# The roots of the first layer's router norms, made by ScalarE and VectorE instead of by GpSimd's power

### What does this kernel compute?

```python
def _layernorm(x, axis=-1, eps=1e-05):
    m = jnp.mean(x, axis=axis, keepdims=True)
    v = jnp.var(x, axis=axis, keepdims=True)
    return (x - m) / jnp.sqrt(v + eps)

x = x + attn_a(_layernorm(x))       # 16 sequences of 256, one head of 128
x = x + ffn(_layernorm(x))          # the norm whose root changes
x = x + attn_b(_layernorm(x))       # causal, 16 heads of 8
x = x + ffn(_layernorm(x))
...
# ffn, N = 4096 tokens, 8 experts, capacity 1280
logits = x @ router_w
combine, dispatch = _top2_gating(logits, capacity)
expert_in = jnp.einsum('nec,nh->ech', dispatch, x)
hmid = jax.nn.silu(jnp.einsum('ech,ehf->ecf', expert_in, w1) + b1[:, None, :])
expert_out = jnp.einsum('ecf,efh->ech', hmid, w2) + b2[:, None, :]
y = jnp.einsum('nec,ech->nh', combine, expert_out)
shared = jax.nn.silu(x @ sw1 + sb1) @ sw2 + sb2
out = y + SHARED_SCALE * shared
```

### What was edited?

For the first layer VectorE adds the epsilon to the four variances (`root[0]`), ScalarE takes the logarithm and then the exponential of minus half of it (`root[2]`), and VectorE makes one Newton step of three operations, which writes `rstd2`. GpSimd's `attn_a` then has all its ordinary roots of the attention first and the 64 dispatches behind them, with no router root between. The second layer keeps GpSimd's power.

```diff
             def rstd2_of(n):
...
-                pool.wait_ge(S.ln2_ve, n)
+                pool.wait_ge(S.ln2_ve, n - PAIRS)
...
             def attn_a():
-                for q in range(7):
+                for q in range(PAIRS):
                     rstd_of(q, q + 1)
-                rstd2_of(1)
-                rstd_of(7, 8)
-                rstd2_of(2)
-                done = 0
-                for i in range(2, PAIRS):
-                    upto = 4 + DISPATCHED * (i - 2)
-                    for k in range(done, upto):
-                        dispatch(0, k)
-                    done = upto
-                    rstd2_of(i + 1)
-                for k in range(done, 2 * NT):
+                for k in range(2 * NT):
                     dispatch(0, k)
...
+            def root2(n):
+
+                act.wait_ge(S.ln2_ve_dve, n + 1)
+                need(act, S.ln2_rstd, n)
+                act.activation(root[:, 1, :], root[:, 0, :], ACT.Ln).then_inc(S.ln2_log, 1)
+                act.wait_ge(S.ln2_log, n + 1)
+                act.activation(root[:, 2, :], root[:, 1, :], ACT.Exp, scale=-0.5).then_inc(S.ln2_root, 1)
+
             def attn_a_pair(i):
                 n = 2 * i
                 if valid(i):
                     p_copy(n)
+                if valid(i - 1):
+                    root2(i - 1)
                 if 0 <= n + 2 < SEQS:
                     g_copy(n + 2)
...
             def moe(l, start, upto):
                 last = PAIRS * (l + 1) - 1
                 for w in range(start, upto):
+                    if w == start and l == 0:
+                        root2(last)
                     silus(l, w)
...
             # VectorE, stats2_end
                 if n > PAIRS:
 
                     dve.wait_ge(S.ln2_nb, min(n - PAIRS, PAIRS - 2))
+                elif n > 0:
+
+                    dve.wait_ge(S.ln2_rstd, n)
                 for j in range(4):
                     a = dve.bn_aggr(mv2[:, j, :], st2[:, j, :])
                 a.then_inc(S.ln2_mv, 1)
+                if n < PAIRS:
+                    dve.wait_ge(S.ln2_mv, n + 1)
+                    dve.tensor_scalar(root[:, 0, :], mv2[:, :, 1], EPS, None, ALU.add).then_inc(S.ln2_ve_dve, 1)
+
+            def newton2(n):
+
+                v, r, t = root[:, 0, :], root[:, 2, :], root[:, 3, :]
+                dve.wait_ge(S.ln2_root, n + 1)
+                dve.tensor_tensor(t, v, r, ALU.mult).then_inc(S.ln2_newton, 1)
+                dve.wait_ge(S.ln2_newton, 2 * n + 1)
+                dve.scalar_tensor_tensor(out=t, in0=t, scalar=-0.5, in1=r, op0=ALU.mult, op1=ALU.mult).then_inc(S.ln2_newton, 1)
+                dve.wait_ge(S.ln2_newton, 2 * n + 2)
+                dve.scalar_tensor_tensor(out=rstd2[:, :], in0=t, scalar=1.5, in1=r, op0=ALU.add, op1=ALU.mult).then_inc(S.ln2_rstd, 1)
...
             # VectorE, attn_a_pair
                 if 0 <= n + 1 < SEQS:
                     maxes(n + 1)
+                if led:
+                    newton2(i - 1)
                 for j in range(PLACED):
...
             # VectorE, moe
                     if w == start:
+                        if l == 0:
+                            newton2(last)
                         for j in range(4):
                             norm_r(last, j)
```

More of the change, by code:

```diff
@@ L121, in build @@
         st = sb("st", [P, 4, 6]); mv = sb("mv", [P, NT, 2]); ve = sb("ve", [P, NT]); rstd = sb("rstd", [P, NT])
+        root = sb("root", [P, 4, 4])
         st2 = sb("st2", [P, 4, 6]); mv2 = sb("mv2", [P, 4, 2]); ve2 = sb("ve2", [P, 4]); rstd2 = sb("rstd2", [P, 4])
@@ L216, in build @@
         S.ln2_rstd = sem("ln2_rstd")
+        S.ln2_ve_dve = sem("ln2_ve_dve")
+        S.ln2_log = sem("ln2_log")
+        S.ln2_root = sem("ln2_root")
+        S.ln2_newton = sem("ln2_newton")
         S.ln_nb = sem("ln_nb")
```

### Where does the old version spend its time?

How to read it: one execution, slowest core, us unless ns; L and a number is a source line. 1 busy time by engine, 2 the same in 40 slices (tenths; PEclk the granted TensorE clock), 3 DMA queues, 4 the chain that set the end, 5 groups by cost and what they waited for, 6 DMA issues and landing times. The chain is left out here.

```text
span 876.5 us, 18726 instructions
## 1 busy us (share of the span) xinstructions
PE 773.0 (88%) x6472; PEld 694.7 (79%) x6472; DVE 490.4 (56%) x1626; ACT 440.4 (50%) x1071; POOL 429.1 (49%) x545
## 2 busy tenths in 40 slices
PE   5877575899999999799999999999968699999995
PEld 4766464899999998578787787777757699999994
DVE  4865472445444436777687777866635435444437
ACT  2533332344444443576767776776634244444455
POOL 4355565325555562144344665665664335555540
PEclk9998866999999999999999999999978799999999
DMA  7881101113332222422422342233010214323229
GB/s 269 313 319 34 36 32 45 58 47 100 118 101 84 81 86 89 140 74 90 128 74 73 107 123 99 78 93 100 17 39 27 65 53 119 103 80 104 81 68 243
DMA packets 78164, 87.42 MB, mean 100 GB/s; under 512 B 12744, under 2 KB 66602, under 8 KB 77944
## 3 DMA queue, kind: packets, MB, share of 16 engines
q1 hardware_dynamic: 67872, 68.60, 25.3%
q0 software_dynamic: 9216, 17.34, 5.8%
q10 hardware_dynamic: 984, 0.29, 0.1%
HBM read 48.59 MB, written 39.65 MB: 101 GB/s over the span
## 5 line engine op out<-in xcount | busy, mean ns | idle before, releaser
L1170 ACT ACTIVATE hT<-bank,bias_T 128x256 f32<-128x256 f32 x448 | 175.3, 475 | 238.8 <-PE bank L813 187.0
L545 POOL DMA_INDIRECT y_rows<-yo,row_cur x160 | 157.5, 985 | 161.4 <-DVE yo L1675 122.0
L1762 DVE TENSOR_REDUCE negp<-bank 128x2 f32<-128x512 f32 (+1 forms) x192 | 128.3, 688 | 70.1 <-PE bank L877 64.9
L834 PE MATMUL bank<-w_s,hT 128*128 128x128 f32 x1280 | 156.0, 275 | 1.1 <-ACT hT L1170 1.1
L530 POOL DMA_INDIRECT x_slots<-xr,slot_u x128 | 128.5, 1004 | 50.6 <-issue 33.4
L834 PEld LDWEIGHTS bank<-w_s,hT 128*128 128x128 f32 x1280 | 150.0, 192 | 1.3 <-ACT hT L1170 1.3
L813 PE MATMUL bank<-xT_hl,w_hl 128*128 128x256 f32 x960 | 135.1, 290 | 6.4 <-DVE xT_hl L1552 3.9
L581 POOL TENSOR_SCALAR_AFFINE_SELECT pt<-pt 128x512 f32<-128x512 f32 x128 | 79.4, 643 | 123.8 <-ACT pt L1230 123.6
L1230 ACT ACTIVATE pt<-bank 128x512 f32<-128x512 f32 x192 | 107.7, 596 | 60.7 <-PE bank L905 51.0
L813 PEld LDWEIGHTS bank<-xT_hl,w_hl 128*128 128x128 f32 x960 | 120.4, 191 | 8.3 <-issue 5.2
L1675 DVE TENSOR_TENSOR yo<-bank,b_b 128x256 f32<-128x256 f32 x80 | 33.9, 424 | 153.4 <-PE bank L834 115.5
(11 more groups left out here) (205 smaller groups left out, 1273.7 us busy)
## 6 DMA issues: line engine op xcount, KB each, us to landing
xg<-x_slots SPq DMA_DIRECT2D x80, 136.0 KB
w_s<-in_L_ffn_w SPq DMA_DIRECT2D x32, 256.0 KB
qk_rows<-qks SPq DMA_DIRECT2D x16, 512.0 KB, 3.9
bdk<-qk_rows SPq DMA_DIRECT2D x192, 32.0 KB
qc<-qk_rows SPq DMA_DIRECT2D x48, 128.0 KB
x_slots<-xg SPq DMA_DIRECT2D x1, 5440.0 KB, 21.4
y_rows<-xg SPq DMA_DIRECT2D x1, 4096.0 KB
bdk<-y_rows SPq DMA_DIRECT2D x1, 4096.0 KB, 13.4
```

Of the source, the lines that this page charges most:

```text
L545: pool.indirect_dma_start(y_rows, bass.IndirectOffsetOnAxis(ap=row_cur[:, g % ROWS, j:j + 1], axis=0), yo[:, g % RING, j, :], None, bounds ...
L834: m = pe.matmul(yb(w, l)[:, j * P:(j + 1) * P], hT[:, w % 2, f, j * P:(j + 1) * P], wt[:, f, :], start=(f == 0), stop=(f == FT - 1))
L1170: a = act.activation(hT[:, w % 2, f, :], HB[2 * (w % 2) + f // 2][:, (f % 2) * 256:(f % 2) * 256 + 256], ACT.Silu, bias=bias_T[:, b0 + f:b ...
L1762: dve.tensor_reduce(dst, AB[(g + k) % 2][:, :].rearrange("p (j k) -> p j k", j=heads), AX.X, ALU.max, negate=True).then_inc(S.amax_done, 1)
```

### How long did it take before?

| | |
|---|---|
| time, median of 3 runs | 884.27 us |
| time of the profiled execution | 878.28 us |
| its span in the profile | 876.5 us |
| PE busy | 773.0 us (88%) |
| DVE busy | 490.4 us (56%) |
| ACT busy | 440.4 us (50%) |
| POOL busy | 429.1 us (49%) |
| mean granted TensorE clock | 0.956 of full speed |
| power of the router's norms, L513, 8 in the first layer | 8.2 us, 1031 ns each |
| indirect DMAs of the first layer's rows, L530, 64 | 64.2 us, 1003 ns each |

### What happened to the run time?

New time over old: 1.008, so slower.

The changed kernel took 891.97 us (median of 23 executions, 884.83 to 897.51), the kernel before 884.83 us (median of 23, 879.24 to 890.04). The ratio is 1.008 with a 95% interval of 1.0056 to 1.0104: slower by about 7 us.

What follows compares the result with a forecast made beforehand. No engine full: a loop of waits between TensorE, VectorE and ScalarE bounds the first attention stage. With a shared table 5 + 1 - 2.7, about 3 to 4 us more; other delays make it 889 us, 8 in 10 between 879 and 903.

Steps and rivals of the forecast that it cites:

- the likeliest side: Whole kernel: slower by over 0.5% had chance 0.55, within 0.5% 0.28, faster by over 0.5% 0.17.
- GpSimd's power is hardly on the path, at most 2.7 us to gain: First attention stage: VectorE's norms waited for GpSimd's power only 2.7 us in all, so at most that is gained.
- The dispatches' end doesn't move for the roots taken from between them: GpSimd's dispatches: it had already waited 6.08 us for the last pair's slots, and the last eight follow those.
- the strongest way to the faster side: Earlier dispatches: less DMA traffic when the experts begin, last pair's slots earlier, 2.7 us of waits gone; 877 us.
- VectorE's four small operations cost about 5 us: VectorE in the loop: four operations about 1 us a pair, about 0.6 us reaching TensorE, some 5 us over 8 pairs.
- ScalarE's two small functions fit into its idle time: ScalarE, first attention stage: logarithm and exponential fit into its 3.20 us of idle time.
- Logarithm and exponential share a table, a little likelier than not: ScalarE's router root: one extra table load of 1.28 us is enough; held a little likelier.
- The likeliest case of the prediction: Shared table on ScalarE: sum about 3 to 4 us slower, drawn by other delays to 889 us.
- Without a shared table it is 2.6 us of loads and about 2.5 us a pair, some 17 us: ScalarE's root: two loads each, 2.6 us; norm some 2.5 us later in each of 7 pairs, about 17 us.
- the less likely case: ScalarE's logarithm and exponential don't share a table, so each root has two loads; about 17 us.
- the loop: First attention stage: pairs run through waits between TensorE, VectorE and ScalarE, with GpSimd hardly in it; added work lies there.

Runs made afterwards that it cites:

- The second couple of loads: Changed kernel with logarithm, exponential, logarithm, exponential in place of one of each, so four table loads a pair: 922.63 us, ratio 1.043 to the kernel before.

### Why was the prediction right and where its steps were wrong?

The kernel before took 884.83 us and the changed one 891.97 us, 0.8% more; 889 us had been forecast, with slower as the likeliest side. **The cause is the two table loads of ScalarE that each of the 8 roots brings, and they cost because the router's norm waits for them.** Three numbers show it. With a copy in place of the logarithm, so that the 16 loads fall away and all other new instructions stay, the kernel took 0.9959 of the time before (0.993 to 0.9988), against 1.008 with the loads. With the same 16 loads in the kernel before, their output unread, it took 1.0019 of that time (0.9996 to 1.0042). And with no added load, but two more powers on GpSimd, which bring the norm some 2.2 us later in each pair, it took 1.0162 of that time (1.0099 to 1.0225). The way from there to the end is TensorE's fixed order. Its transposes of the router's tiles wait for the norm and stand ahead of the next probabilities' transposes and the next scores. In 0 to 150 us they waited 12.7 us instead of 3.1. The two traces differ in the clock too, so these waits show the way and not the amount: TensorE's whole idle time ahead of the first expert was 54.9 us before and 55.4 us after, and its 828 matmuls were busy 124.9 us at a granted clock of 0.88 and 143.3 us at 0.79. At nearly one clock (0.81 and 0.83) that idle time was 50.8 us with the loads unread and 59.2 us with the loads on the path and the dispatches in their old blocks, which is 8.4 us more.

Point by point:

- **GpSimd's power is hardly on the path, at most 2.7 us to gain.** VectorE's 2.7 us of waiting for the power vanished, and 11.5 us of waiting for ScalarE came in its place. But the sum of the waits was not the power's share of the path. In each of the 8 pairs of the kernel before the first norm began 0.03 or 0.04 us behind the power's end (82.10 and 82.14 us in one of them); VectorE had other work for most of that time, so little of it was counted as waiting. What the power's removal alone gives wasn't measured. With the loads away and VectorE's four new operations in place the kernel was 0.41% faster, some 3.6 us with an interval of 1.1 to 6.2, so 2.7 us as an upper bound isn't borne out.
- **The dispatches' end doesn't move for the roots taken from between them.** That held. The last eight began after a wait for the last pair's slots in both kernels (6.08 us before, 5.13 us after). With the dispatches put back into their old blocks, the changed kernel took 1.0091 of the time before (1.0059 to 1.0123) instead of 1.008. So the strongest way to the faster side, less traffic for the experts through earlier dispatches, gave nothing that these runs resolve.
- **VectorE's four small operations cost about 5 us.** This step failed. With the four operations in place and the loads away the kernel was 0.4% faster than before. Each took 0.16 to 0.17 us, as was read from the rows, but the distance from the variances to the norm grew only from 1.82 to 2.19 us in the median pair, since GpSimd's two operations with their handovers fell away on the same path. The prediction took the norm to start right behind VectorE's counts and one maximum. But VectorE's `sel` stood between them too, and the norm started at 82.14 us with the power's end at 82.10. So 0.6 us a pair was set against a gain counted elsewhere, in the waits, instead of adding up both versions of the one path. And what did remain, 0.4 us, gave no net loss. What the four operations cost apart from what GpSimd's gave back isn't shown.
- **ScalarE's two small functions fit into its idle time.** As far as ScalarE's own time goes this held, even with the loads: logarithm, exponential and 16 loads with their output unread left the kernel before at 1.0019 of its time (0.9996 to 1.0042). What cost was that their output came late.
- **Logarithm and exponential share a table, a little likelier than not.** This failed. The trace has 8 loads for each of the two. The likeliest case of the prediction was thus not the one that came about.
- **Without a shared table it is 2.6 us of loads and about 2.5 us a pair, some 17 us.** The mechanism was right and the size was too large. The changed kernel lost 7 us; the loads alone are 1.008 / 0.9959 = 1.012, some 11 us. A large part of the reason is in the timeline: the first of the two loads needs no input and runs while ScalarE would be waiting for the variance. In one pair of the changed kernel it began 0.68 us before VectorE started to add the epsilon, and 0.4 us of it lay behind that sum. The smallest distance from variance to norm went from 1.78 to 2.96 us, so by 1.2 us and not by 2.5; 8 times that is 9.4 us. In the median pair it is 3.30 us with the dispatches held, 1.5 us more than before; the changed kernel's own median of 4.20 us has stops of ScalarE in it.
- **The time.** The 889 us came near the measured 892 because two errors met: a net cost of VectorE's operations that isn't there, and a cost of loads that was held for the less likely case and put too high there. The direction rested on the right observation, that the norm lies on the loop and GpSimd's dispatches don't.

What stays open: why the kernel with a copy for the logarithm is 0.4% faster than the kernel before, although its norm comes a little later. VectorE no longer waits for GpSimd there and GpSimd has no router root, but putting the dispatches back into blocks changed nothing in the kernel with loads. The two weren't tried together. Open is also how much of the loss passes through TensorE's clock. The median over the executions of the mean granted clock was 0.943 in the changed kernel and 0.949 in 19 executions of the kernel before, but also 0.945 with the unread loads, which lost nothing that is resolved, and 0.952 with the copy. No run held the clock fixed.

The second couple of loads cost more than its own length: 1.043 against 1.008, some 31 us, for 8 times 3.0 us of added distance. Against the changed kernel with its dispatches held (clock 0.83), TensorE ahead of the first expert was idle 79.1 instead of 59.2 us, and its matmuls were busy 146.5 instead of 135.7 us at a clock of 0.78. So in these two traces some 20 us are idle time and some 11 us longer matmuls at the slower clock; why the clock was lower wasn't tried.

### What carries over to other kernels?

Before two functions of ScalarE replace one slow operation of another engine, count the table loads in a trace of the build itself: a couple of 0.2 us functions brought 2.6 us of loads. Ask then whether something waits for what comes out. The same 20.5 us of loads cost nothing where nothing read it, and about 11 us where TensorE's order hung on it. Don't take the total of the waits for an operation as its share of the path: look whether its end coincides with the consumer's start in every pair. To price a change of engine, add up both versions of the path from the same input to the same consumer, handovers and loads included, and look whether a load can run before the input is there.

### What did the runs show of the hardware that had not been expected?

In these runs a table load didn't wait for the input of the function behind it. In the changed kernel it began at 79.52 us, right behind ScalarE's last copy, and the tile that the logarithm reads was written from 80.20 us on. In the kernel with unread functions it began at 103.68, before the aggregation at 104.21 that the function waits for.

In the first attention stage ScalarE stops for some microseconds several times an execution though its known inputs are there, and TensorE and VectorE come to a stop behind it, while GpSimd goes on issuing its indirect DMAs. The timeline of the changed kernel shows one such stop:

```profile
71.68 0.39 PE L652 MATMUL bank<-ident,xn 128*128 128x128 f32 x2
72.82 0.97 POOL L536 DMA_INDIRECT x_slots<-xr,slot_u  x1 [0.30 <-issue]
74.10 0.97 POOL L536 DMA_INDIRECT x_slots<-xr,slot_u  x1 [0.30 <-issue]
75.38 0.97 POOL L536 DMA_INDIRECT x_slots<-xr,slot_u  x1 [0.30 <-issue]
76.14 0.38 ACT L1106 ACTIVATE gT<-bank 128x256 f32<-128x256 f32 x1 [7.91 <-remote]
...
77.32 0.23 ACT L1121 ACTIVATE G<-S_ 128x32 f32<-128x32 f32 x1
...
77.49 1.12 PE L679 MATMUL bank<-ident,probs 128*128 128x128 f32 x4 [5.42 <-ACT probs L1099]
77.59 0.19 DVE L1424 SCALAR_TENSOR_TENSOR t<-MK,G 128x32 f32<-128x32 bf16 x1 [5.92 <-issue]
```

The inputs of ScalarE's `gT` copy, the matmuls of L662, had ended at 70.95 us, and the copy began at 76.14. The profile names "remote", which is no cause within the core that it could see. The other two engines waited for ScalarE: TensorE for its `probs`, as the row says, and VectorE, where the row says "issue", for `G` of L1121. The code waits there for `G`, which ended at 77.55, and VectorE began at 77.59. The kernel before has such stops too: 21.6 us in four waits of ScalarE's `gT` copy alone. How many there are and where they fall differs from kernel to kernel, and they lengthen some of the distances. In the pair of the changed kernel with the largest, 7.50 us, ScalarE's copy ahead of the root began 3.2 us behind the start of the aggregation, after a wait of 2.5 us for "remote". What causes them wasn't tried.

Whether the stops are why single executions lie some 10 us apart isn't shown. The granted clock goes with the time: it was 0.946 in the fastest of the changed kernel's executions (884.83 us) and 0.930 in the slowest (897.51 us).
